# Copying the softmax sums out of PSUM before taking their reciprocals, in an attention and feed-forward kernel on eight cores

### What does this kernel compute?

```
x = x + layernorm(attn(layernorm(x)))
x = x + layernorm(ffn(layernorm(x)))
```

```
scores = einsum('bhqd,bhkd->bhqk', q, k) / sqrt(128)
scores = where(causal, scores, -1e9)
attn   = softmax(scores, axis=-1)
out    = einsum('bhqk,bhkd->bhqd', attn, v)
```

### What was edited?

The reciprocal no longer reads PSUM. At the end of each head VectorE copies the row of sums into the SBUF tile `recb` and marks it (`sumse`); TensorE may overwrite the row of sums after that mark. The reciprocal then works in place in `recb`, one head at a time: that of an even head one chunk later, that of an odd head two chunks later, after the mask of that chunk. The broadcast on TensorE is moved from 4 (even head) and 7 (odd head) chunks behind the head's last chunk to 6 and 9, and the multiplication on VectorE from 4 and 7 to 7 and 10. The copy into `recb` waits for the broadcast of three heads before, which reads the same row.

```diff
@@ TensorE, emit_tail
                     if h >= 3:
-                        b.wtm(te, f"{pp}ii:recip:{h - 3}")
+                        b.wtm(te, f"{pp}ii:sumse:{h - 3}")
...
-                    pending_rb.append((h, j + 4 + 3 * (h % 2)))
+                    pending_rb.append((h, j + 6 + 3 * (h % 2)))
@@ VectorE
+            pend_recip = []
+
+            def flush_recip(j):
+                while pend_recip and pend_recip[0][1] <= j:
+                    hh, _ = pend_recip.pop(0)
+                    r0 = 32 * (hh % 3)
+                    v.reciprocal(out=b.recb[r0:r0 + 1, :], in_=b.recb[r0:r0 + 1, :])
+                    b.mark(f"{pp}ii:recip:{hh}", b.s_dv)
...
                 if kc == NC - 1:
+                    r0 = 32 * (h % 3)
                     b.wtm(v, f"{pp}ii:mmsu:{j}")
                     v.tensor_copy(out=AP(a1t, 512 * h, [[16384, 128], [1, 512]]),
                                   in_=b.pb[2 + h % 2][:])
                     b.mark(f"{pp}ii:evace:{h}", b.s_dv)
-                    if h % 2 == 1:
-                        for hh in (h - 1, h):
-                            v.reciprocal(out=b.recb[32 * (hh % 3):32 * (hh % 3) + 1, :],
-                                         in_=b.pb[4][32 * (hh % 3):32 * (hh % 3) + 1, :])
-                            b.mark(f"{pp}ii:recip:{hh}", b.s_dv)
-                    pend_norm.append((h, j + 4 + 3 * (h % 2)))
+                    if h >= 3:
+                        b.wtm(v, f"{pp}ii:mmrb:{h - 3}")
+                    if h == 0:
+                        b.wtm(v, f"{pp}i:mmB")
+                    v.tensor_copy(out=b.recb[r0:r0 + 1, :], in_=b.pb[4][r0:r0 + 1, :])
+                    b.mark(f"{pp}ii:sumse:{h}", b.s_dv)
+                    pend_recip.append((h, j + 1 + h % 2))
+                    pend_norm.append((h, j + 7 + 3 * (h % 2)))
                 flush_norm(j)
+                flush_recip(j)
+            flush_recip(10 ** 9)
             flush_norm(10 ** 9)
```

### Where does the old version spend its time?

One profiled execution on the slowest core, in us unless ns is written; L12 is line 12 of the kernel. 1 busy time (PEld: TensorE's weight loads), 2 busy tenths in 40 slices (PEclk: granted clock), 3 DMA queues, 4 the chain that ended last, 5 costly groups with the idle time before them and its releaser, 6 DMA issues.

```text
span 4021.4 us, 36918 instructions; the slowest of 8 cores (3960.5 to 4021.4 us)
## 1 busy us (share of the span) xinstructions
PE 2706.0 (67%) x9902; PEld 938.5 (23%) x9902; DVE 1115.4 (28%) x1796; ACT 955.0 (24%) x1599; POOL 903.9 (22%) x1707
## 2 busy tenths in 40 slices
PE   1555619865666678816884288588988988708882
PEld 0112203321111123302331133122222233303331
DVE  4342630024455420031002100334344310131003
ACT  2221110013333311130111000155655511131110
POOL 1122004530000024402442154200000045403441
PEclk9668759986777689957997699689989889858986
DMA  9994049960000049946785898400000079846874
GB/s 207 199 211 70 6 138 138 127 90 0 0 1 0 0 68 124 122 104 99 106 110 108 225 126 123 59 1 1 1 1 1 1 97 128 118 107 90 113 103 115
DMA packets 399892, 345.59 MB, mean 86 GB/s; under 512 B 173520, under 2 KB 388688, under 8 KB 389200
## 3 DMA queue, kind: packets, MB, share of 16 engines
q0 software_dynamic: 255344, 223.54, 41.4%
q1 hardware_dynamic: 141328, 97.66, 9.8%
q10 hardware_dynamic: 3024, 22.02, 1.8%
HBM read 516.20 MB, written 16.78 MB: 133 GB/s over the span
## 4 chain that ended last, share of the span: by engine, by line
PE 48%; DMA 19%; DVE 16%; issue 10%; POOL 3%; ACT 2%; SPq 1%; DVEq 1%; ACTq 0%; POOLq 0%
PE pb L890 9%; PE pb L692 9%; DVE a L53 6%; PE pb L786 6%; PE pb L744 6%; PE pb L782 5%; PE pb L1215 5%; DMA wbuf<-wkv_t 5%; DVE recb L53 4%; DMA wbuf<-wb_t 4%; DMA a<-x 3%; PE pb L762 2%; DVE sm L53 2%; PE pb L363 2%; DMA a<-a 2%
## 5 line engine op out<-in xcount | busy, mean ns | idle before, releaser
L53 DVE CAST a<-pb 128x512 bf16<-128x512 f32 x272 | 188.2, 692 | 1718.3 <-PE pb L1246 523.4
L53 ACT ACTIVATE probs<-pb,bvec 128x512 bf16<-128x512 f32 x768 | 527.7, 687 | 571.9 <-PE pb L744 507.5
L782 PE MATMUL pb<-probs,V 128*128 128x512 bf16 x768 | 331.0, 431 | 224.3 <-DVE probs L53 174.7
L874 POOL DMA_DIRECT2D wbuf<-wo_t x256 | 135.3, 530 | 1432.5 <-PE pb L890 1371.8
L53 ACT ACTIVATE x<-a 128x512 bf16<-128x512 bf16 (+1 forms) x224 | 181.9, 812 | 1080.1 <-DVE sm L53 541.3
L692 PE MATMUL pb<-a,wbuf 128*128 128x512 bf16 x1024 | 262.1, 414 | 229.4 <-DMA a<-a 175.9
L1215 PE MATMUL pb<-wbuf,a 128*128 128x512 bf16 x1376 | 346.7, 400 | 30.1 <-DMA wbuf<-wb_t 28.6
L744 PE MATMUL pb<-a,KT 128*128 128x512 bf16 x768 | 332.8, 434 | 3.7 <-ACT probs L53 3.7
L786 PE MATMUL pb<-probs,onesb 128*1 128x512 bf16 x768 | 323.2, 421 | 0.0
L53 DVE TENSOR_TENSOR probs<-probs,masks 128x512 bf16<-128x512 bf16 x512 | 217.7, 425 | 337.6 <-ACT probs L53 322.2
L890 PE MATMUL pb<-wbuf,a 128*128 128x512 bf16 x1024 | 266.8, 419 | 55.4 <-DVE a L53 51.1
(11 more groups left out here) (93 smaller groups left out, 2109.7 us busy)
## 6 DMA issues: line engine op xcount, KB each, us to landing
a<-x SPq DMA_DIRECT2D x43, 1024.0 KB, 7.7
wbuf<-wb_t POOLq DMA_DIRECT2D x344, 128.0 KB, 4.0
wbuf<-wq_t POOLq DMA_DIRECT2D x256, 128.0 KB, 4.3
wsmall<-wq_t POOLq DMA_DIRECT2D x256, 128.0 KB, 4.4
wbuf<-wo_t POOLq DMA_DIRECT2D x256, 128.0 KB, 4.4
wsmall<-wo_t POOLq DMA_DIRECT2D x256, 128.0 KB, 4.5
a<-x ACTq DMA_DIRECT2D x21, 1024.0 KB, 9.0
probs<-wb_t POOLq DMA_DIRECT2D x168, 128.0 KB, 4.1
```

Of the source, the lines that this page charges most:

```text
L53: ins = f(*a, **k)
L782: te.matmul(out=b.pb[2 + h % 2][:], lhsT=b.V[:, 1024 * kc + 128 * h2:1024 * kc + 128 * (h2 + 1)], rhs=b.probs[:, 512 * (j % 4):512 * (j % ...
L874: b.inc(g.dma_start(out=b.wchunk_buf(idx, 8), in_=b.wo_h[128 * hc:128 * (hc + 1), 512 * og:512 * (og + 1)]), sem, 16)
```

### What were the times without the change?

| What | Value |
|---|---|
| Time, median of 2 runs | 4025.34 us (4011.45 to 4039.22) |
| Profiled execution, its time | 4023.04 us |
| Profiled execution, span of its slowest core | 4021.4 us |
| TensorE busy | 2706.0 us, 67% of the span |
| VectorE busy | 1115.4 us, 28% of the span |
| RECIPROCAL `recb<-pb`, 1x512 | 64 times, mean 3350 ns, 214.4 us |
| CAST `a<-pb` (eviction), 128x512 | 272 times, mean 692 ns, 188.2 us |
| TENSOR_TENSOR `probs<-probs,masks` | 512 times, mean 425 ns, 217.7 us |
| Scores matmul L744 | 768 times, mean 434 ns, 332.8 us |
| 937 to 1446 us, attention of the first pass | TensorE busy 349.31 of 509.00 us, granted clock 0.72 |
| 2621 to 3235 us, attention of the second pass | TensorE busy 535.83 of 614.00 us, granted clock 0.90 |

### Faster or slower?

Change in run time: -2.2%.

The changed kernel took 3939.89 us (median of 11 runs) against 4021.16 us (10 runs) before. The ratio is 0.9778, with a 95% interval of 0.9739 to 0.9816, so that it stays open whether the gain is over 2%. The profiled execution took 3917.31 us and its slowest core spanned 3915.7 us.

A forecast was written before the change was run, and what follows sets the result against it. TensorE's waits behind VectorE's paired reciprocals, and the half clock after them, were taken as the cost: 16 us saved in the first pass plus 51 us in the second, together about 65, taken as 60; 3965 us, range 3895 to 4015.

The forecast's parts named there:

- shorter waits: Second pass, per pair: the 3.31 us wait goes, the copy costs 0.7, the broadcast may wait 1.9; 0.7 us left.
- the clock not falling: Second pass, per pair: 4 chunks no longer slowed by 0.63 us each, worth about 2.5 us.
- the broadcast's wait for its reciprocal: Second pass: the first head's broadcast, five chunks behind, may wait some 1.9 us for its reciprocal.
- the long one: First pass, per pair: TensorE's 8.34 us wait for the next mask keeps one reciprocal and a copy, about 5.7 us.
- 0.7 us more at the first head's end: First pass, per pair: the copy of the first head adds 0.7 us.
- about 1 us for the second reciprocal: First pass, per pair: the second reciprocal shows about 1 us behind two chunks at the low clock.
- the clock still falls: First pass: about 1 us a pair is saved, 16 us over 16 pairs, and the granted clock falls all the same.
- The slower case: First pass: second reciprocal hidden behind nothing, 3.35 us outweighing the saving by 1.4 us a pair, about 4050 us; slower 0.04.

### Why was the prediction right in its time and partly wrong in its reasons?

**The main cause.** Of the 91 us by which the two attention stages became shorter, 55 lie in the second pass. They need two parts of the change together: the copy that frees the row of sums, and the broadcast two chunks later. TensorE had met the same reciprocal at two places, once where it overwrites the sums and once where it broadcasts the reciprocal. With the copies taken out of the changed kernel, it waited 3.3 us a pair at the first place and the pass took 621.5 us. With the broadcasts (and VectorE's multiplications behind them) put back early, it waited about 2.4 us a pair at the second place and the pass took 616.0 us. With both it took 561.7 us; before, 617.2 us. Delaying the second reciprocal is not needed there: with both reciprocals of a pair taken together the pass took 565.1 us. The other 36 us lie in the first pass, where the time at half clock decides as much as the waits: with copies and the delayed second reciprocal but the broadcast early it took 481.0 us in place of 504.9 us, and the later broadcast and multiplication took it on to 469.0 us.

**The total.** The forecast was 3965 us, a gain of 60 us; the medians differ by 81 us. The time is in the range, and the gain was forecast at three quarters of its size. A gain of over 2% was given 0.30 and one within 2% 0.66; the measured ratio of 0.9778 lies so near the border that its interval (0.9739 to 0.9816) holds both.

**The second pass: 51 us forecast, 55.5 us measured, from other terms.** The forecast gave 0.7 us a pair to shorter waits and 2.5 us a pair to "the clock not falling". Idle time fell from 79.7 to 51.9 us, 1.7 us a pair. The forecast took the broadcast's wait for its reciprocal as 1.9 us; nearly all of these waits were under 1.6 us, and half of them under 0.6 us. The clock does fall, after the wait of 2.0 us at the first head's end, but in total it is at half rate for 69.7 us in place of 129.1 us. The remaining 28 us (55.5 - 27.8) are put down to that: by an estimate, 59.4 us less at half rate are worth half of it, 29.7 us, if TensorE works throughout. That the sum came out so near is luck: the forecast had about 1 us a pair too little for the waits and about 0.8 us too much for the clock.

**The first pass: 16 us forecast, 35.9 us measured.** The waits were sized well: per pair 5.7 us forecast for the long one and 5.49 us measured, 0.7 us more at the first head's end and 0.80 us measured, about 1 us for the second reciprocal and 1.18 us measured. Idle time fell by 18.6 us. The step that failed is "the clock still falls", priced as if it then cost the same: the time at half clock fell from 274.1 to 243.7 us. Behind the long wait the clock rose after 8.9 us (median) before; after, it was back 3.2 us behind it in 58 of 120 pairs and 13.2 us behind it in the others. The forecast left the later broadcast out of the first pass entirely. Made alone on the kernel before, the later broadcast and multiplication took this pass from 504.9 to 446.9 us, more than the whole change, with the wait of 8.34 us still there and idle time only 7 us less, because the half-clock time fell to 176.5 us.

**The parts do not add up, since each moves the clock.** On top of the later broadcast and multiplication, the copies cost 40 us in the first pass (446.9 to 487.0 us), with 24 us more idle time and 70 us more at half clock. Delaying the second reciprocal then gives 18 us back (487.0 to 469.0 us). Delaying it without the copies made the pass 20 us longer (446.9 to 467.3 us) although TensorE idled 33 us less; half-clock time grew by 81 us.

**The risk named.** The slower case needed the second reciprocal of a pair to show in full in the first pass, 3.35 us. It showed 1.18 us, the rest being hidden behind two chunks whose masks stood before it.

**How the later broadcast acts in the first pass.** With only VectorE's multiplication moved, the pass took 481.7 us: in 96 of 120 pairs the broadcast still came at half clock, and the clock was 0.50 for about 9.6 us after the wait without a gap in TensorE's work. With both moved but VectorE's wait for the broadcast kept, it took 493.7 us: the clock rose before the broadcast, but fell again for 3.4 us behind about half of the broadcasts with their wait of 0.59 us (123 of 236). With both moved and no such wait it took 446.9 us, the clock rising before the broadcast in 111 of 120 pairs, 3.4 us behind the wait (median). The Trainium skill ("TensorE: Matmul & The Clock Gate", section "Part 1: The HAM clock gate") says that the half rate is the default and that activity releases it. The trace agrees: 0.50 follows each long wait, and 1.00 comes back while TensorE works. The page's section "HAM oscillation — how this bites in real kernels" describes work that starts cold after every wait for a DMA, there of about 3 to 5 us. Here it starts at half clock after every wait of 8.34 us, and after most of the waits of 2.0 us too (93 of 120 in the changed kernel's second pass).

**The same move in the second pass.** Made on the kernel before, it cost time there: the pass took 632.5 us with VectorE's wait for the broadcast kept and 634 us (on two cores) without it, in place of 617.2 us, the wait of 3.3 us being the same. With the multiplication alone moved it took 617.2 us as before, so the cost is the broadcast's. Before, the first broadcast came 1.3 us behind that wait, at half clock, and the clock rose 7.8 us behind the wait. Moved, with VectorE's wait kept, it came 4.5 us behind the wait, in 112 of 120 pairs still at half clock, and the clock rose only 11.7 us behind the wait (medians). In the 8 pairs in which the clock rose first, it was back after 3.3 us. So the later place gains where it brings the broadcast behind the rise of the clock, and costs where it does not.

**What stays open.** Why the clock rises so late when the broadcast comes at half clock is not shown further than this order of events. Nor is it shown why in the changed kernel's first pass the clock is back early in one half of the pairs and late in the other. A kernel with the copies in the second pass only was not tried.

### What carries over to other kernels?

When a wait for a slow result is removed, look for the next place on the same engine that needs that result: here the copy with the early use gave 1 us in the second pass, the later use without the copy made it 15 to 17 us longer, and both together gave 55 us. Read the granted clock behind each wait besides the wait itself, because 33 us less idle time can come with a longer stage. A matmul that depends on another engine, placed right after a long wait, is worth trying some chunks later, together with the instruction with which the other engine waits for it: it gained 58 us where the clock had risen by then, and cost about 15 us where it had not.

### What was not expected of the hardware?

The granted clock fell after waits as short as 2.0 us: in the pair shown of the changed kernel's second pass it was 1.00 up to and through that wait and 0.50 for 3.4 us about 1.6 us behind it, and 93 of 120 such waits were followed by a fall. Even a gap of 0.59 us next to a broadcast (a one-row fp32 matmul, 1.12 us for its two pieces) was followed by 3.4 us at 0.50 in 123 of 236 cases, while with broadcast and multiplication both moved, and no such gap, none of the broadcasts in the first pass was followed by a fall before the end of the next head. And TensorE can be at half clock without a gap for 9.6 us: with the broadcast placed within that stretch it took 2.07 us and the clock rose only later, while in the same kernel with the broadcast two chunks later the clock was back about 3 us after the wait. A reciprocal of one row of 512 takes 3.34 us from SBUF and 3.35 us from PSUM, so reading SBUF does not make it faster; the copy of that row costs 0.68 us, as much as the eviction of 128 rows (0.69 us).
